# Graph convolution on one core: two early chunks per step, and 24 instead of 16 chunks fetched by TensorE

**Trace summary.** How to read it: one execution, slowest core, us unless ns; L and a number is a source line. 1 busy time by engine, 2 the same in 40 slices (tenths; PEclk the granted TensorE clock), 3 DMA queues, 4 the chain that set the end, 5 groups by cost and what they waited for, 6 DMA issues and landing times.

```text
span 1970.2 us, 22015 instructions
## 1 busy us (share of the span) xinstructions
PE 1392.7 (71%) x5588; PEld 1003.8 (51%) x5588; DVE 958.4 (49%) x2408; ACT 730.4 (37%) x1206; POOL 1458.6 (74%) x1459
## 2 busy tenths in 40 slices
PE   2003545565554555569999999999999989999957
PEld 1003544554544545545555555655565556555547
DVE  7994443434434334425444445444454444544537
ACT  4992111111111111144544445453544444454401
POOL 7776777777777777777777777777777777777750
PEclk9999576566676666779999999999999999999966
DMA  5113222222222222222222222222222222222201
GB/s 108 27 26 97 86 69 64 75 65 72 83 63 75 64 64 85 63 54 75 59 53 74 65 58 64 64 64 65 68 54 64 74 59 64 64 64 59 63 20 33
DMA packets 86762, 126.40 MB, mean 64 GB/s; under 512 B 32085, under 2 KB 33762, under 8 KB 86574
## 3 DMA queue, kind: packets, MB, share of 16 engines
q0 software_dynamic: 46080, 49.97, 12.5%
q1 hardware_dynamic: 38972, 74.81, 11.6%
q10 hardware_dynamic: 1650, 1.04, 0.2%
HBM read 122.34 MB, written 3.37 MB: 64 GB/s over the span
## 4 chain that ended last, share of the span: by engine, by line
POOL 57%; issue 21%; PE 9%; DVE 8%; DMA 3%; POOLq 1%; DVEq 0%; SPq 0%; ACT 0%
POOL ring L493 57%; DVE early L776 5%; PE psum L1124 4%; PE psum L1151 3%; DMA ring<-node_table,idx 3%; PE psum L1210 2%; DVE ring L960 1%; DVE sums L949 0%; POOLq L490 0%; DMA node_table<-table_sb 0%; DMA sums<-in_dst 0%; DVEq L949 0%; DVE ring L793 0%; POOLq L486 0%; SPq L334 0%
## 5 line engine op out<-in xcount | busy, mean ns | idle before, releaser
L493 POOL DMA_INDIRECT ring<-node_table,idx x1312 | 1331.5, 1015 | 402.0 <-issue 396.2
L1124 PE MATMUL psum<-ring 128*128 128x144 f32 x2624 | 489.7, 356 | 382.7 <-DVE ring L960 374.2
L1151 PE MATMUL psum<-table_sb,early_x 128*128 128x455 f32 x1792 | 708.2, 548 | 0.0
L1124 PEld LDWEIGHTS psum<-ring 128*128 128x128 f32 x2624 | 457.4, 248 | 426.1 <-DVE ring L960 402.1
L1151 PEld LDWEIGHTS psum<-table_sb,early_x 128*128 128x128 f32 x1792 | 335.7, 191 | 314.8 <-issue 314.8
L840 DVE TENSOR_TENSOR wroot<-e_w,ring 128x8 f32<-128x8 f32 x164 | 30.7, 187 | 770.5 <-DMA ring<-node_table,idx 770.5
L611 ACT ACTIVATE early_x<-early,minus_ids 128x256 f32<-128x256 f32 x448 | 297.5, 746 | 8.3 <-PE psum L1151 8.1
L586 ACT ACTIVATE ring<-attr 128x512 f32<-128x512 f32 x164 | 103.2, 629 | 389.7 <-DVE attr L843 389.7
L572 ACT COPY idx<-e_src 128x16 uint32 (+1 forms) x82 | 16.6, 202 | 431.9 <-DMA ring<-node_table,idx 431.7
L461 POOL DMA_INDIRECT early_x<-in_x,early_idx x128 | 122.2, 954 | 45.6 <-issue 41.5
L877 DVE TENSOR_TENSOR early<-psum,digit_hot 128x455 f32<-128x455 f32 x128 | 80.9, 632 | 132.0 <-PE psum L1151 130.0
(11 more groups left out here) (148 smaller groups left out, 818.6 us busy)
## 6 DMA issues: line engine op xcount, KB each, us to landing
attr<-in_edge_attr SPq DMA_DIRECT2D x81, 512.0 KB
ring<-node_table,idx POOLq DMA_INDIRECT x1312, 2.4
early<-in_src SPq DMA_DIRECT2D x16, 512.0 KB, 5.0
early<-in_edge_attr SPq DMA_DIRECT2D x32, 256.0 KB, 2.7
early<-key_rows SPq DMA_DIRECT2D x16, 512.0 KB, 3.8
early_x<-in_x,early_idx POOLq DMA_INDIRECT x128, 2.4
node_table<-table_sb SPq DMA_DIRECT2D x1, 1666.0 KB, 6.7
table_sb<-in_x SPq DMA_DIRECT2D x1, 1372.0 KB
```

What stands on the lines that cost most here:

```text
L493: nc.gpsimd.indirect_dma_start(out=feat[:, u, j, D:BLOCK], out_offset=None, in_=table, in_offset=bass.IndirectOffsetOnAxis(ap=idx[:, u, j: ...
L1124: last = nc.tensor.matmul(to[:, 0:3 * WINDOW], features[:, j, 0:2 * D], hots[:, j].rearrange("p k n -> p (k n)"), start=(j == 0), stop=(j ...
L1151: last = nc.tensor.matmul(pick_ps[k % 2].rearrange("p (b c) -> p b c", b=SPLIT), node_hot[:, k, a], table_sb[:, a * SPLIT:(a + 1) * SPLIT, ...
```

**Old kernel.**

- median of three runs: 1961.72 us
- profiled execution: 1972.03 us
- its span, mean granted TensorE clock: 1970.2 us, 0.847
- TensorE busy: 1392.7 us (71%)
- VectorE busy: 958.4 us (49%)
- ScalarE busy: 730.4 us (37%)
- GpSimd busy: 1458.6 us (74%)
- chain that ended last: GpSimd 57%, issue 21%, TensorE 9%, VectorE 8%, DMA 3%
- gathers from `node_table` (L493): 1312, 1015 ns each
- fetch matmuls (L1151): 1792 records, 708.2 us busy

**Task.**

```python
def _mixed(x, weights, edge_weights, edge_attr, Wgcn, ..., src, dst):
    seg = lambda v: jax.ops.segment_sum(v, dst, num_segments=n)
    xs = x[src]
    deg_w = jnp.maximum(seg(edge_weights), 1.0)
    deg_c = jnp.maximum(seg(jnp.ones_like(edge_weights)), 1.0)
    norm = edge_weights / jnp.sqrt(deg_w[src] * deg_w[dst])
    gcn = seg(norm[:, None] * xs) @ Wgcn + bgcn
    sage = x @ Wsage_s + seg(xs) / deg_c[:, None] @ Wsage_n + bsage
    agg_w = seg(edge_weights[:, None] * xs)
    gin = ((1.0 + gin_eps) * x + agg_w) @ Wgin + bgin
    gconv = x @ Wgc1 + agg_w @ Wgc2 + bgc
    eop = seg(edge_weights[:, None] * jax.nn.relu(xs + edge_attr)) @ Wedge + bedge
    ops = jnp.stack([gcn, sage, gin, gconv, eop])
    return jnp.einsum('k,knd->nd', weights, ops)
...
x = _layernorm(x + _L0_gnn_ref(x, ...), axis=-1)
```

**Modification.** The first 8 steps hold two early chunks each (one after every second late chunk), where 16 steps held one. 24 chunks are picked, and the late chunks are 156. A picked chunk is spread over five slots (late chunks) with 2, 1, 2, 1 and 2 tiles, where a unit of half a chunk had three slots with 1, 1 and 2. ScalarE builds node hots in slots 0, 1, 2 and 4 of the five, and does the ReLU of a unit behind the late chunk of slots 0 and 3. VectorE picks each slot's tiles one slot later. `digit_hot` is stored in bf16, and `e_digit` lies in the scratch tile.

```diff
-PICKED = 16
+PICKED = 24
+PAIR = UNROLL // 2
+EARLY_STEPS = EARLY // PAIR
-SLOTS = 3
+SLOTS = 5
-TURN_UNITS = 4
-TURN_STEPS = TURN_UNITS * SLOTS // UNROLL
-ROUNDS = UNITS // TURN_UNITS
+TURN_CHUNKS = 4
+TURN_STEPS = TURN_CHUNKS * SLOTS // UNROLL
+ROUNDS = PICKED // TURN_CHUNKS
...
-        digit_hot = sb("digit_hot", [P, PICKED * TILES, SPLIT])
+        e_digit = scratch[:, 0:PICKED * TILES]
+        digit_hot = sb("digit_hot", [P, PICKED * TILES, SPLIT], BF16)
...
-            return ((0,), (1,), (2, 3))[m % SLOTS]
+        def tiles_of(r):
+            return (((0, 0), (0, 1)), ((0, 2),), ((0, 3), (1, 0)), ((1, 1),), ((1, 2), (1, 3)))[r]
+        HOT_BLOCKS = {0: (0, 0), 1: (0, 1), 2: (1, 0), 4: (1, 1)}
...
# ScalarE, early step
                     for u in range(UNROLL):
+                        c = i * PAIR + u // 2
+                        if u % 2 == 0:
+                            act.wait_ge(src_all_loaded, (v * EARLY + c + 1) * 16)
+                            nc.scalar.activation(high_e, src_all, ACT.Square, bias=minus_mid[:]).then_inc(distance_ready, 1)
+                            act.wait_ge(early_product, v * EARLY + c + 1)
+                            nc.scalar.copy(feat_e[:, :, D:2 * D], early_x[:, c]).then_inc(early_copied, 1)
                         late_chunk(i, u)
-                        if u == 1:
+                        if u % 2:
...
# ScalarE, turn
-                    for m in range(TURN_UNITS * SLOTS):
-                        n, c, half = s * TURN_UNITS + m // SLOTS, s * (TURN_UNITS // 2) + m // (2 * SLOTS), m // SLOTS % 2
-                        if m % SLOTS != 1:
-                            hot_nodes(n, c, half, m % SLOTS // 2)
-                        late_chunk(EARLY + s * TURN_STEPS + m // UNROLL, m % UNROLL)
-                        if m % SLOTS == 0 and (begun or m):
-                            relu_unit(n - 1, (m // SLOTS + 1) % 2)
+                    for m in range(TURN_CHUNKS * SLOTS):
+                        c, r = s * TURN_CHUNKS + m // SLOTS, m % SLOTS
+                        if r in HOT_BLOCKS:
+                            half, pair = HOT_BLOCKS[r]
+                            hot_nodes(2 * c + half, c, half, pair)
+                        late_chunk(EARLY_STEPS + s * TURN_STEPS + m // UNROLL, m % UNROLL)
+                        if r == 0 and (begun or m):
+                            relu_unit(2 * c - 1, 1)
+                        if r == 3:
+                            relu_unit(2 * c, 0)
...
# VectorE, turn
-                        if m % SLOTS:
-                            pick(n, c, half, tiles_of(m - 1))
+                        if r:
+                            for half, k in tiles_of(r - 1):
+                                pick(2 * c + half, c, half, (k,))
+                            if r == 3:
+                                unit_features(2 * c, c, 0)
                         elif begun or m:
-                            pick(*before, tiles_of(m - 1))
-                            unit_features(*before)
+                            pick(2 * c - 1, c - 1, 1, (2, 3))
+                            unit_features(2 * c - 1, c - 1, 1)
+                            add_unit(2 * c - 2, c - 1, i * UNROLL + u - LAG + 1)
+                        if r == 2 and (begun or m > SLOTS):
+                            add_unit(2 * c - 1, c - 1, i * UNROLL + u - LAG + 1)
...
# TensorE, turn
                         late_chunk(i, u)
-                        for k in tiles_of(m):
-                            pick_tile(n, k)
-                        if m % SLOTS == 1 and (begun or m > SLOTS):
-                            unit_product(n - 1, (m // SLOTS + 1) % 2)
+                        for half, k in tiles_of(r):
+                            pick_tile(2 * c + half, k)
+                        if r == 4:
+                            unit_product(2 * c, 0)
+                        if r == 1 and (begun or m > SLOTS):
+                            unit_product(2 * c - 1, 1)
```

More of the change, by code:

```diff
@@ L65 @@
 SPLIT = 7
-SLOTS = 3
+SLOTS = 5
 HALF = TILES // 2
 UNITS = 2 * PICKED
-TURN_UNITS = 4
-TURN_STEPS = TURN_UNITS * SLOTS // UNROLL
-ROUNDS = UNITS // TURN_UNITS
+TURN_CHUNKS = 4
+TURN_STEPS = TURN_CHUNKS * SLOTS // UNROLL
+ROUNDS = PICKED // TURN_CHUNKS
 ROUND = 1.5 * 2.0 ** 23
-assert CHUNKS == STEPS * UNROLL and EARLY % UNROLL == 0 and EARLY <= LATE_STEPS and ACCS == UNROLL > LAG and NT >= WINDOW and NT % GROUP == 0 and 2 * PAD > WINDOW
-assert BASE % UNROLL == 0 and SPLIT * SPLIT == NT and LATE_STEPS == EARLY + ROUNDS * TURN_STEPS + 1 and TURN_UNITS * SLOTS % UNROLL == 0 and TURNS == 2 * TURN and 2 * WINDOW % TURN == 0
+assert CHUNKS == STEPS * UNROLL and EARLY % UNROLL == 0 and EARLY_STEPS <= LATE_STEPS and ACCS == UNROLL > LAG and NT >= WINDOW and NT % GROUP == 0 and 2 * PAD > WINDOW
+assert BASE % UNROLL == 0 and SPLIT * SPLIT == NT and LATE_STEPS == EARLY_STEPS + ROUNDS * TURN_STEPS + 1 and TURN_CHUNKS * SLOTS % UNROLL == 0 and TURNS == 2 * TURN and 2 * WINDOW % TURN == 0
 def build(nc, x, src, dst, edge_attr, edge_weight, mix, Wgcn, bgcn, Wsage_s, Wsage_n, bsage,
@@ L178, in build @@
         e_key = sb("e_key", [P, PICKED, TILES])
-        e_digit = sb("e_digit", [P, PICKED * TILES])
-        digit_hot = sb("digit_hot", [P, PICKED * TILES, SPLIT])
+        e_digit = scratch[:, 0:PICKED * TILES]
+        digit_hot = sb("digit_hot", [P, PICKED * TILES, SPLIT], BF16)
         wroot_g = sb("wroot_g", [P, HALF])
@@ L298, in early_landed @@
             return (v + 1) * ((EARLY - HEAD) * TILES * 16) + HEAD * TILES * 16
-        def tiles_of(m):
-            return ((0,), (1,), (2, 3))[m % SLOTS]
+        def tiles_of(r):
+            return (((0, 0), (0, 1)), ((0, 2),), ((0, 3), (1, 0)), ((1, 1),), ((1, 2), (1, 3)))[r]
+        HOT_BLOCKS = {0: (0, 0), 1: (0, 1), 2: (1, 0), 4: (1, 1)}
         def node_tile(i):
@@ L389, in load_last @@
                                      edge_attr[start:start + CHUNK, :].rearrange("(p j) d -> p (j d)", p=P)).then_inc(attr_loaded[1], 16)
-                with sp.Fori(0, EARLY) as i:
-                    for half in range(2):
+                with sp.Fori(0, EARLY_STEPS) as i:
+                    for half in range(PAIR):
+                        e, start = v * EARLY + i * PAIR + half, sp.snap((i * PAIR + half) * CHUNK)
                         load_attributes(i, half)
@@ L395, in _ @@
                             sp.wait_ge(product_g, v * UNITS + 2)
[L396 to L402, removed]
+                        sp.wait_ge(roots_product, e + 1)
+                        sp.dma_start(src_all, src[bass.ds(start, CHUNK)].rearrange("(a e) -> a e", a=1)
+                                     .to_broadcast([P, CHUNK])).then_inc(src_all_loaded, 16)
+                        sp.wait_ge(early_relu_ready, e + 1)
+                        sp.dma_start(attr_e.rearrange("p j d -> p (j d)"),
+                                     edge_attr[bass.ds(start, CHUNK), :].rearrange(
+                                         "(p j) d -> p (j d)", p=P)).then_inc(attr_e_loaded, 16)
                 sp.wait_ge(key_stored, 16)
                 with sp.Fori(0, ROUNDS) as s:
-                    for m in range(TURN_UNITS * SLOTS):
-                        if m % (2 * SLOTS) == 2:
-                            c = s * (TURN_UNITS // 2) + m // (2 * SLOTS)
+                    for m in range(TURN_CHUNKS * SLOTS):
+                        c = s * TURN_CHUNKS + m // SLOTS
+                        if m % SLOTS == 3:
                             sp.wait_ge(early_product, (v + 1) * EARLY + 1)
@@ L412, in _ @@
                         if m % 2:
-                            load_attributes(EARLY + s * TURN_STEPS + m // UNROLL, m % UNROLL // 2)
-                        if m % (2 * SLOTS) == 4:
-                            c = s * (TURN_UNITS // 2) + m // (2 * SLOTS)
+                            load_attributes(EARLY_STEPS + s * TURN_STEPS + m // UNROLL, m % UNROLL // 2)
+                        if m % SLOTS == 4:
                             sp.wait_ge(early_product, (v + 1) * EARLY + 1)
@@ L588, in early_step @@
                 def early_step(i):
[L589 to L592, removed]
                     for u in range(UNROLL):
+                        c = i * PAIR + u // 2
[4 more added lines that the diff above has]
+                            nc.scalar.copy(feat_e[:, :, D:2 * D], early_x[:, c]).then_inc(early_copied, 1)
                         late_chunk(i, u)
-                        if u == 1:
-                            act.wait_ge(early_summed, v * EARLY + i + 1)
+                        if u % 2:
+                            act.wait_ge(early_summed, v * EARLY + c + 1)
                             nc.scalar.activation(feat_e[:, :, 0:D], attr_e, ACT.Relu).then_inc(early_relu_ready, 1)
@@ L616, in turn @@
                 def turn(s, begun=True):
-                    for m in range(TURN_UNITS * SLOTS):
```

(99 more changed lines are left out.)

**Effect.** New time over old: 1.022, so slower.

The kernel after the change takes 2006.37 us (median of eight runs, 2002.08 to 2009.03) where the one before took 1962.48 us (eight runs beside it, 1957.05 to 1966.41): 44 us more, a ratio of 1.022 with a 95% interval of 1.0205 to 1.0236. The change makes the kernel slower by 2.2%.

What follows compares the result with a forecast made beforehand. GpSimd's gathers were taken to bound the first stage, TensorE the second: before 1690 us, after 32 x 10.5 + 24 x 59 = 1752, 62 more, shaded to 56; 1961.7 + 56 = 2018 us, range 1972 to 2050.

Steps and rivals of the forecast that it cites:

- Step 1: Second stage: GpSimd's gathers no longer set the pace, so the 85 us of the 64 gathers removed would not go.
- Step 2: Second stage: TensorE's fetches, late products, unit products and node parts need 55.4 us a period, over GpSimd's 53.
- Step 3: Second stage: ScalarE's unit ReLU and node hots ahead of the late ReLU make TensorE stand about 3 us each period.
- Step 4: Second stage: a period of five late chunks takes 59 us, with the wait and a possibly slower product behind it.
- Step 5: First stage: halved to 32 late chunks, shrinking by 32 x 10.5 = 336 us; doubled early work fits TensorE's idle half.
- The 6 us by which it was shaded: Whole kernel: the summed loss of 62 us was lowered a little, to 56 us.
- The rival: Second stage: ScalarE reaches the hots early, TensorE runs gapless at 55.4 us, kernel near 1938 us; chance of faster 0.14.

**Why the change made the kernel slower, and where the prediction held.**

The measured time lies in the forecast range and the two main steps, the new owner of the pace and the stop, were right; two sizes were off, and two terms that the forecast left out nearly cancelled by luck. The change fetches 24 instead of 16 chunks by TensorE, five late chunks to each where there were six, and does the early chunks in pairs. It took 2006.4 us against 1962.5; forecast were 2018 us in a range of 1972 to 2050.

**The main cause.** In the stage with picked chunks the pace went over from GpSimd's gathers to TensorE, and an order of work on ScalarE stops TensorE on top. A period of five late chunks takes 57.9 us. Of these the gathers need 53.2, measured with one of seven fetch matmuls left out (1887.5 us in all). TensorE alone needs 54.7, measured with the ReLU of the unit moved behind the next late chunk's (1929.1 us in all). The rest, 3.2 us a period or 77 us in 24, is the stop and what follows it: TensorE stands for 55 us in all, the late product behind nine of the 24 stops is slow, which makes 15 us, and about 7 us are not told apart. Break-even lies at 57.9 - 44 / 24 = 56.1 us. So the denser fetching by itself would have paid (1929 us, ratio 0.981); it is the stop that turns the gain of 33 us into a loss of 44.

**Step 1, that GpSimd would lose the pace** although 64 gathers go: right. GpSimd fell from 226 instructions in 300 us to 206 to 209, and with one of seven fetch matmuls left out, and nothing else changed, it came back to 228. GpSimd also waited 88.5 us of 1100 for copies of its indices in the kernel after, but the chain of that stage holds hardly a gather, so these waits do not set the time.

**Step 2, TensorE's own work, 55.4 us a period** from start-to-start times: 54.7 measured with no gap, once the ReLU of the unit was moved. The sum took too much for the small parts, 2.8 us for unit products and node parts where the timeline has 2 x 0.98 and about 0.35; that is 0.5 of the 0.7. Most of the rest is a matter of counting: the stage is measured from its first fetch, so it lacks one late product, and period by period the timeline has 54.8 us (1310.52 to 1365.33). The 5.35 us of a tile and the 1.96 us of a late product held to 0.01 us.

**Step 3, that an order of work on ScalarE stops TensorE** for 3 us a period at the product of slot 4: it stands there, or at the node part just ahead of it, for 1.9 to 2.5 us, 2.3 on average. The forecast had the unit's ReLU begin 2.8 us after the end of the tile; it begins 2.3 us after it (1326.55 to 1328.88). With its consequences the stop costs 3.2. The mechanism is right, and moving that one ReLU removed it wholly.

**Step 4, 59 us a period with all**, 1.1 too many: 0.7 from step 2, and 0.4 from the stop, for which the forecast had 3.0 plus 0.6 for a slow product behind it and the runs showed 3.2 together. Over 24 periods that is 26 us.

**Step 5, that the first stage would shrink by 32 x 10.5 = 336 us and nothing else would change.** This step failed, on both sides. The first fetch came 320.7 us earlier, 15 less. One part is that the last early chunk now ends the first stage, and only behind its product can the keys be loaded and the first hots be built: a stop of TensorE of 11.5 us, at the end of which the next late product is 7.3 us later than where plain late chunks follow. The other is that a late chunk at the gathers' own pace takes 10.2 us, as plain late chunks between the stages showed, and 32 x 0.28 = 9. On the other side the end from the last fetch on is 17.1 us shorter. By the traces TensorE now runs further behind the gathers: the last gather starts 6.1 us after the end of the last fetch, where it started 26.6 us after it before the change. It is not a matter of which engine sets the pace: with one of seven fetch matmuls left out the gathers kept their full pace, and the end was short as well, 74.5 us. The prediction had no term for either side, and that +15 and -17 nearly cancel is luck. The 6 us by which it was shaded had no term behind them. Its 62 us of gross loss (56 after shading) against 34.6 in the profiled spans is -26 from step 4, +15 and -17 from step 5, which gives 34. The medians of eight runs are 44 us apart, the profiled execution of the kernel before having been 9.6 us above its median, so this sum by parts is good to about 10 us.

**The rival, that the stop doesn't come and the kernel ends near 1938 us**, did not happen, but its arithmetic came within 9 us: with the stop removed the kernel took 1929.1 us.

**Doing the early chunks in pairs** costs nothing by itself: alone, it gave a ratio of 0.997 (0.9949 to 0.999). The number of picked chunks isn't the cause either: with 16 of them at the same density, and the other eight gathered in plain late chunks, the kernel took 2019.8 us, more than with 24. That kernel keeps the stop in its 16 periods, 51 us by the 3.2 measured, which is nearly all of its loss (an estimate; no run took the stop out of it).

How far TensorE was from full could be misread in both directions. Before the change it was busy 280 of 300 us, 93%; a gapless period of six late chunks would take 54.7 + 1.96 = 56.7 us of the 63.6, which is 89%. The Trainium skill ("Perfetto Trace Analysis", section "Identifying the Most-Contended Engine") says that matmul busy time is a poor measure of how close one is to roofline, since matmuls are pipelined, and wants MFU, the share of the peak rate, and the busy share of weight loads read instead. The first half agrees here, 93 against 89%. For the weight loads the trace doesn't agree: with TensorE gapless, weight loads were busy 181 of 300 us, only 60%. For these fp32 matmuls the measurement decides: start-to-start times in the timeline told the room that was left, and neither busy share did.

What stays open: why the kernel with only the early chunks paired was 9 us faster than the one before, and what the last 7 of the 77 us are. The changeover was only read from traces; no kernel took it away alone.

**What to carry to other kernels.**

Before work is moved to an engine that seems to have room, sum its work over one period by start-to-start times, and do the same for the engine that is relieved: here 54.7 against 53.2 us. Of the 85 us that the eight chunks would give at the gathers' pace, 33 came in once the stop was gone, and 75 in the one run that had a seventh of the fetch work left out. Then lay out the in-order engines that feed it slot by slot. A short instruction that waits long, put ahead of a long one that could already run, stops the consumer once each period; moving it one slot on was worth 77 us. And look where the moved work could be spread thinner: with 16 chunks fetched at the density of the change, TensorE was busy 177 of 420 us in one stretch and set the pace in the next. No run spread it over both.

**What the runs showed of the hardware.**

After a stop of much the same length TensorE sometimes went on slowly and sometimes not. In the kernel after, the late product took 3.87 us behind a stop of 2.41 us (at 1394.00) and 2.20 us behind another of 2.41 (at 1859.01). Of the 24 stops in the second stage nine were followed by a late product of 3.56 to 3.90 us: six of the 18 right in front of one, and three of the six in front of a node part. The stretch had a granted clock of 0.99, against 1.00 with the stops gone. A late product of 3.9 us is near twice one of 2.1, as the two levels of the clock, 1.2 and 2.4 GHz, would make it. The Trainium skill ("TensorE: Matmul & The Clock Gate", section "What's actually happening") says that the gate lets the clock through at half or at full rate and that what watches the activity runs free of the kernel, so that the point of change varies; the pair of equal stops above agrees. The length of a stop alone does not decide it here; what else does, no run here shows.
